# Scatters one group behind instead of two in GpSimd's loop over pairs

**Profile.** The page is one execution under the profiler, slowest core; times in us unless marked ns, Lnnn a source line. Parts: engine busy times, 40 slices in busy tenths (PEclk is TensorE's granted clock), DMA queues, the critical chain, the costliest instruction groups (busy, mean ns, idle before and its releaser), DMA issues.

```text
span 462.4 us, 10819 instructions
## 1 busy us (share of the span) xinstructions
PE 412.7 (89%) x3088; PEld 381.4 (82%) x3088; DVE 301.5 (65%) x807; ACT 246.3 (53%) x592; POOL 217.9 (47%) x179
## 2 busy tenths in 40 slices
PE   2999999999999999869998998998989989989940
PEld 2999999999999988759787997987978978789730
DVE  2443888798797998974664674866756756756510
ACT  2335655455554646833564665656656556566330
POOL 0012201211012244544767667868787686777542
PEclk9999999999999999997998999999999999999975
DMA  7557586776867565475968788878888877978673
GB/s 246 184 160 252 184 269 209 212 224 206 261 208 229 167 230 128 86 133 152 191 175 138 146 164 129 166 130 166 157 138 160 164 121 153 148 142 167 79 108 45
DMA packets 37377, 77.77 MB, mean 168 GB/s; under 512 B 10192, under 2 KB 10576, under 8 KB 36704
## 3 DMA queue, kind: packets, MB, share of 16 engines
q0 software_dynamic: 16256, 39.10, 46.5%
q1 hardware_dynamic: 21088, 38.26, 26.6%
HBM read 49.84 MB, written 35.78 MB: 185 GB/s over the span
## 4 chain that ended last, share of the span: by engine, by line
PE 46%; DMA 19%; issue 11%; DVE 10%; POOL 8%; ACT 2%; SPq 1%; POOLq 1%; ACTq 0%; DVEq 0%
PE ps_xc L1204 19%; DMA rows<-xc_rows,gather_ix 11%; POOL out L448 6%; PE ps_rows L1312 4%; DMA out<-y_out,scatter_ix 4%; PE ps_y L1196 3%; PE ps_hid L1196 2%; PE ps_y L1197 2%; PE ps_y L1198 2%; PE ps_hid L1197 2%; PE ps_hid L1198 2%; DMA x_in<-in_xT 2%; PE ps_lora L1196 2%; DMA bias_col<-in_base_bT 2%; POOL rows L437 2%
## 5 line engine op out<-in xcount | busy, mean ns | idle before, releaser
L448 POOL DMA_INDIRECT out<-y_out,scatter_ix x72 | 117.4, 1630 | 42.1 <-issue 16.3
L437 POOL DMA_INDIRECT rows<-xc_rows,gather_ix x72 | 73.1, 1016 | 54.0 <-issue 19.1
L1196 PE MATMUL ps_hid<-g_hi,w_hi 128*128 128x256 f32 x288 | 81.9, 284 | 2.0 <-DVE g_lo L1041 2.0
L1197 PE MATMUL ps_hid<-g_lo,w_hi 128*128 128x256 f32 x288 | 81.7, 284 | 0.0
L1198 PE MATMUL ps_hid<-g_hi,w_lo 128*128 128x256 f32 x288 | 81.6, 283 | 0.0
L1196 PE MATMUL ps_y<-w_hi,h_hi 128*128 128x512 f32 x144 | 61.7, 428 | 7.3 <-DVE h_lo L1048 6.6
L1056 DVE TENSOR_TENSOR y_raw<-ps_y,b_sb 128x512 f32<-128x512 f32 x72 | 49.5, 689 | 15.1 <-PE ps_y L1198 15.0
L1196 PEld LDWEIGHTS ps_hid<-g_hi,w_hi 128*128 128x128 f32 x288 | 55.3, 192 | 3.8 <-issue 2.3
L1197 PE MATMUL ps_y<-w_lo,h_hi 128*128 128x512 f32 x144 | 58.1, 404 | 0.0
L1198 PE MATMUL ps_y<-w_hi,h_lo 128*128 128x512 f32 x144 | 58.1, 403 | 0.0
L1041 DVE TENSOR_TENSOR g_lo<-ps_rows,g_hi 128x512 fp32r<-128x512 f32 x72 | 46.9, 687 | 15.4 <-ACT g_hi L627 15.3
(11 more groups left out here) (159 smaller groups left out, 849.7 us busy)
## 6 DMA issues: line engine op xcount, KB each, us to landing
x_in<-in_xT SPq DMA_DIRECT2D x32, 256.0 KB, 4.3
w_raw<-in_weights SPq DMA_DIRECT2D x16, 512.0 KB, 4.6
xc_rows<-xc SPq DMA_DIRECT2D x32, 256.0 KB, 2.3
out<-in_x SPq DMA_DIRECT2D x28, 256.0 KB, 3.9
b_sb<-in_b SPq DMA_DIRECT2D x8, 256.0 KB, 4.6
rows<-xc_rows,gather_ix POOLq DMA_INDIRECT x72, 4.1
out<-y_out,scatter_ix POOLq DMA_INDIRECT x72, 5.2
base_nat<-in_base_w SPq DMA_DIRECT2D x1, 1024.0 KB, 5.3
```

The lines of the kernel that those rows point to most:

```text
L437: pool.indirect_dma_start(rows[a][:], None, xc_rows[0:EARLY_BATCHES * TB * P, :] if early else xc_rows, bass.IndirectOffsetOnAxis(ap=gathe ...
L448: pool.indirect_dma_start(out, bass.IndirectOffsetOnAxis(ap=scatter_ix[:, slot:slot + 1], axis=0), y_out[:, slot * D:(slot + 1) * D], None ...
L1196: pe.matmul(dst, sta[0], mov[0], start=start, stop=False)
L1197: pe.matmul(dst, sta[0], mov[1], start=False, stop=False)
```

**Starting point.**

| what | value |
|---|---|
| time, median of 3 runs | 460.66 us (460.17 to 463.33) |
| profiled execution: its own time, its span | 464.27 us, 462.4 us |
| TensorE (matmul) busy | 412.7 us, 89% |
| VectorE, ScalarE, GpSimd busy | 301.5, 246.3, 217.9 us |
| mean granted TensorE clock | 0.971 |
| GpSimd busy in 280 to 320 us | 30.75 of 40 us |
| TensorE busy in 280 to 320, in 440 to 462 us | 37.43 of 40, 5.16 of 22 us |
| chain that ended last: PE, DMA, issue, DVE, POOL | 46%, 19%, 11%, 10%, 8% of the span |

**Task.**

```python
xc   = x @ W_base.T + b_base + 2.0 * lora(x, cond)          # 4096 x 512
logits = cosine(xc, centroids) + xc @ w_route.T             # 4096 x 8
gates  = softmax over the two largest logits of a token
h    = gelu(xc @ w1[e] + b1[e])                             # 512 -> 256
out  = x + sum over e of gates[e] * (h @ w2[e] + b2[e])     # 256 -> 512
```

**Change tried.** GpSimd's loop scatters, after the gather of group g + 2, group g - 1 instead of group g - 2. Group 2's scatters, for which the loop now has no turn, go ahead of it; behind the last gather of the loop come one pair of scatters of the loop's own and three groups (six scatters) instead of four groups (eight).

```diff
             for g in (4, 5):
                 for a in range(2):
                     gather(g, a)
+            for a in range(2):
+                scatter(2, a, 0)
 
             pool.wait_ge(starts_step, 1)
             last_pair = pool.value_load(pairs[0:1, 0:1], min_val=0, max_val=LIST // 4 * E - 2) + 1
@@ with pool.Fori(2, last_pair) as i: for parity in range(2):
                     for a in range(2):
                         gather(2 * i + 2 + parity, a)
                     for a in range(2):
-                        scatter(2 * i - 2 + parity, a, parity)
-            for back in (2, 0):
-                for parity in range(2):
-                    for a in range(2):
-                        scatter(2 * last_pair - back + parity, a, parity)
+                        scatter(2 * i - 1 + parity, a, 1 - parity)
+            for g, parity in ((2 * last_pair - 1, 1), (2 * last_pair, 0), (2 * last_pair + 1, 1)):
+                for a in range(2):
+                    scatter(g, a, parity)
```

**Estimate beforehand.** The prediction took GpSimd as nearly full, about 6.5 us a group against TensorE's 6.5 to 6.8. It summed 460.7 + 1.5 (loop) - 5.5 (end) = 456.7 us, in 452.0 to 461.5.

**Effect.** Change in run time: +1.9%.

The changed kernel takes 469.15 us (467.11 to 472.43, 5 runs) against 460.48 us before (5 runs) on the same chip: ratio 1.019, 95% interval 1.0153 to 1.0228. It is slower by 8.7 us.

The account below looks back on a forecast made before the run.

Parts of the forecast that it names:

- The size of the closed chain: In the loop, gather, landing, scaling, two scatters, gather: 5.0 + 4.3 + 3.85 = 13.15 us for two groups, 6.6 us each.
- The loop's loss: Over the whole loop: up to 0.2 us in some groups, somewhat more where VectorE prepares weights, 1.5 us in all.
- That an average group hardly waits: At the loop's scatters: scaling ended at 297.85 us, that place's scatter started at 297.71, so hardly any wait is gained.
- That the stall before an expert's first scatter stays: At an expert's first scatter: the wait until all earlier scatters have landed was to stay.
- The end: Behind the last gather: one group less, so 5.5 us shorter, 4.5 from the path and about 1 from the clock.
- an earlier last GELU: At the end: last GELU near 438 instead of 442.69 us, 4.5 us off the path.
- a kept clock: At the end: TensorE may keep its clock and give back about 1 us more.
- The slow side: GpSimd waits for ScalarE, later gathers start late: loop loses 16 us, end returns 5.5, 471 us; slower by over 1% 0.13.

**Why the prediction was wrong.**

The changed kernel is 8.7 us slower (469.15 against 460.48 us). The main cause: each scatter now waits for the scaling of its own group, GpSimd's next gather stands behind it, and so two groups take one turn of gather, landing, transposes, down product, scaling, scatters, gather: 14.0 and 14.55 us in a stretch without other stalls, where TensorE undisturbed took 6.48 us a group, 13.0 us for two.

- **The size of the closed chain: wrong, and this is the failed step.** The prediction knew that with scatters one group behind, two groups cannot go faster than this turn, and put it at 5.0 (landing) + 4.3 (scaling) + 3.85 (two scatters) = 13.15 us, 6.6 us a group, which TensorE's own 6.5 to 6.8 us would hide. The changed kernel shows 4.88 + 5.43 + 4.24 = 14.55 us in one turn, 7.28 us a group, and 14.02 us in the turn before it. The scaling term was off most, by 1.1 us: 4.3 us was the time to the end of ScalarE's instruction (counted from 293.59 us in the chain of waits; the timeline has the transposes at 293.42), and the scatter starts only 0.8 us behind that end (295.06 to 295.86), while the end itself came 4.6 us behind the transposes. The first scatter of the pair took 2.04 us where 1.62 had been assumed; that is so in 6 of the loop's pairs only, and makes the difference between a turn of 14.0 and one of 14.5 us. The Trainium skill, "Perfetto Trace Analysis", section "Summary: the profiler window per engine type", lists semaphore propagation among what is hidden from a slice of ScalarE. The trace agrees in that the 0.8 us lie between the two slices and in neither.
- **The loop's loss: put at 1.5 us, measured 16.0 us.** It went from 216.0 to 232.0 us. With every scatter sent to rows of its own, so that none has to wait for another at an expert's start, one group behind was still 12.1 us slower than two (459.3 against 447.2 us), and its loop's scatters stood idle 18.7 us beyond the usual 0.30 us each, against none. With the scaling of each tile done twice (0.72 us more), one group behind was 16.3 us slower than two, 475.9 against 459.6 us. With the scatters one and a half groups behind, again to rows of their own, both the wait (0.7 us) and the loss were gone: 445.2 us.
- **That an average group hardly waits: wrong by its evidence.** The kernel before had its scatter at 297.71 and the end of scaling at 297.85 us, and the prediction read 0.14 us as no wait. It compared a start with an end and left out the hand-over; with 0.8 us for that, the same rows put the scatter about 0.9 us later. The trace after shows GpSimd idle for 0.99 and 0.85 us before such scatters, which is 0.69 and 0.55 us more than the usual 0.30; elsewhere in the loop it is up to 3.0 us. The Trainium skill, "DMA: Bandwidth & Descriptors", section "Anatomy of one DMA — SWDGE (gpsimd) path", says that a DMA's semaphore wait happens on the issuing sequencer. The trace agrees: the scatter at 288.90 us waited on GpSimd for ScalarE, and the gather behind that pair started only at 292.71 us, 0.30 us after the pair.
- **That the stall before an expert's first scatter stays: right, with some growth.** The six of these seven waits that stand ahead of a gather took 12.6 us before and 16.5 us after. Most of the growth is the first one, at 236.41 us, which stood 5.5 us instead of 2.5. The earlier scatters should have landed near 231 us there (the last started at 225.76 us, and a landing took some 5.2 us), but SyncE, which releases it, issued the last of its bias loads only at 234.07 us. That SyncE was what it waited for is read from these times; no run shows it.
- **The end: right in its path, and in its total partly by luck.** Predicted 5.5 us shorter, of which 4.5 by an earlier last GELU and 1 by a kept clock; measured 5.7 (32.7 to 27.0 us). The last GELU came 9.0 us behind the last transposes instead of 13.0, a gain of 4.0 us. The last down product's 12 matmuls started over 2.7 us instead of 4.8 us: before, TensorE had stood 5.9 us ahead of them and the granted clock was 0.57 in their stretch (444.5 to 450.0 us); after, it had stood 1.6 us and the clock stayed at 1.00. That is 2.1 us, not 1. Some of that was lost again by the wait of 3.0 us for a landing, now behind the GELU. With the step to one group behind made only before the last gather, the end shortened by 4.8 us, but the later gather cost 3.5 us, so nothing was gained.
- **The slow side: named, and it came.** The prediction gave 16 us lost in the loop and 5.5 regained for 471 us, as a way that it held unlikely. The kernel measured 469.15 us. Its mechanism, GpSimd waiting for ScalarE and so starting each later gather late, was the right one, and the chance of 0.13 for slower by over 1% was too low. Its 16 us are met partly by luck: they were 9 us from 30 groups and 7 us from seven borders, where the runs without border waits put 11 to 14 us on the groups and the border waits grew by 3.9 us.
- **What stays open:** of the loop's 16.0 us in the profiles, the pair without border waits shows 14.1, in an execution 3.7 us above its median. The rest is not split between the late first border and the clock. After TensorE had waited 2.0, 3.3 and 2.8 us at 226.82, 245.50 and 344.59 us, the granted clock fell to 0.50, the level of 1.2 GHz, for some microseconds; in the loop before, this followed one wait, of 2.0 us at 250.49 us. Added up over such stretches, the granted clock fell short of full by 6.8 us after and 1.7 us before (an estimate: length times one minus the mean clock); in the loops without border waits it did not fall behind 214 us. What of the 5.1 us reached the total is not shown. The profile of the kernel after (columns: stretch, its length, busy us of each engine, granted clock, DMA share, GB/s):

```profile
226.00:234.00 8.00, 6.75 (x31) 5.74 (x32) 3.96 (x12) 3.00 (x8) 3.33 (x3) 0.79 0.90 190
...
244.00:252.00 8.00, 6.50 (x33) 5.87 (x34) 4.19 (x12) 3.16 (x8) 4.01 (x4) 0.79 0.84 164
252.00:300.00 48.00, 43.98 (x289) 38.55 (x289) 28.99 (x84) 28.47 (x65) 35.27 (x26) 1.00 0.77 137
...
343.00:354.00 11.00, 9.41 (x45) 8.36 (x46) 4.82 (x16) 4.06 (x9) 6.26 (x6) 0.69 0.63 124
```

**What to carry to other kernels.**

When a queue issues both the loads for later work and the stores of finished work, a store moved nearer to its producer can delay every load behind it: write down the closed chain through that queue, divide by the number of groups that it spans, and compare with the busiest engine's time for one. Take its terms from start to start, so that hand-overs are in them; a margin of less than 0.5 us a group is none, since 30 groups multiply it. Where one step of lead is too little and two are more than needed, a shift by a single tile can be tried: here it took away the wait, in a kernel whose scatters did not depend on each other; with dependent ones it was not run.

**What the runs showed of the hardware.**

- GpSimd's next indirect DMA starts 0.30 us behind the last when nothing holds it, and about 0.8 us behind the end of the ScalarE instruction that it waits for (295.06 to 295.86, 288.09 to 288.90 us). So a scatter is held up not only when the scaling ends after its turn, but when it ends less than about 0.8 us ahead of it (an estimate from these rows).
- The first scatter of a pair took 1.62 us in most groups of the changed kernel's loop and 2.04 to 2.06 us in 6 of them (295.86 us is one), the same instruction on the same amount of data; the cause was not looked for.
